# Gate logits of batches 4 to 7 in one step of the unit pipeline

## The edit

The steps `logits` of batches 4 to 7 are taken out of four units, and one step in unit 8 does all four products, one after the other, into the four quarters of one bank. One activation by ScalarE on all 128 partitions takes the bank, where four took 32 partitions each. The early logits of the second feed-forward (batches 0 to 3, in the attention) stay as they were.

```diff
@@ -382,12 +382,12 @@
         TAIL = {0: [("reciprocals", NQ - 1), ("turn", 2), ("normal", 3)],
                 1: [("turn", 3), ("normal", 4)],
                 2: [("scale", NQ - 1), ("turn", 4), ("normal", 5)],
-                3: [("out", B - 1), ("turn", 5), ("logits", 4), ("normal", 6)],
-                4: [("turn", 6), ("logits", 5)],
-                5: [("moments", 8), ("logits", 6), ("root", 8)],
+                3: [("out", B - 1), ("turn", 5), ("normal", 6)],
+                4: [("turn", 6)],
+                5: [("moments", 8), ("root", 8)],
                 6: [("invert", 8), ("normal", 7)],
                 7: [("turn", 7)],
-                8: [("logits", 7), ("largest", 1), ("exp", 1)],
+                8: [("logits", 1), ("largest", 1), ("exp", 1)],
                 9: [("invert_sum", 1), ("probs", 1)],
                 10: [("turn_probs", 1), ("choose", 0)],
                 11: [("choose", 1), ("choose", 2)],
@@ -398,10 +398,10 @@
                  2: [("stats", 7), ("moments", 2), ("root", 2)],
                  3: [("invert", 2), ("normal", 4)],
                  4: [("turn", 4), ("normal", 5)],
-                 5: [("turn", 5), ("logits", 4), ("normal", 6)],
-                 6: [("turn", 6), ("logits", 5), ("normal", 7)],
-                 7: [("turn", 7), ("logits", 6)],
-                 8: [("logits", 7), ("largest", 1), ("exp", 1)],
+                 5: [("turn", 5), ("normal", 6)],
+                 6: [("turn", 6), ("normal", 7)],
+                 7: [("turn", 7)],
+                 8: [("logits", 1), ("largest", 1), ("exp", 1)],
                  9: [("invert_sum", 1), ("probs", 1)],
                  10: [("turn_probs", 1), ("choose", 0)],
                  11: [("choose", 1)],
@@ -430,13 +430,13 @@
                 steps += (TAIL if f else GATE1).get(u, [])
             return steps
 
-        def rows_count(f, b):
-            return b + 1 if f else b + 1 - TPB
+        def rows_count(f, g):
+            return TPB * f + g
 
         UNIT_USES = {"layer1": lambda f, u: [(F[f]["h1_ready"], u + 1)], "layer2": lambda f, u: [(F[f]["relu2_done"], 2 * u + 2)],
                      "layer3": lambda f, u: [(F[f]["l3_drained"], u + 1)], "sums": lambda f, g: [(s_sz, NQ)],
                      "turn": lambda f, b: [(F[f]["x_high"], b + 1)],
-                     "logits": lambda f, b: [(F[f]["lgs_rows"], rows_count(f, b))],
+                     "logits": lambda f, b: [(F[f]["lgs_rows"], rows_count(f, 1))],
                      "out": lambda f, b: [(s_ya, B)],
                      "turn_probs": lambda f, g: [(F[f]["probs_taken"], 1)],
                      "picks": lambda f, g: [(F[f]["wT_ready"], 2), (F[f]["ind_taken"], 1), (F[f]["wsum_done"], 1)]}
@@ -904,7 +904,8 @@
                         elif stage == "turn":
                             turn_x(f, arg, bank)
                         elif stage == "logits":
-                            logits(f, arg, bank)
+                            for b in range(TPB, B):
+                                logits(f, b, bank)
                         elif stage == "out":
                             out_proj(arg, bank)
                         elif stage == "turn_probs":
@@ -1256,6 +1257,10 @@
                 act.wait_ge(s["logits_done"], b + 1)
                 act.activation(GW[f][b // TPB]["lgs"][rows, :], bank[rows, :], ACT.Identity, bias=gbc[rows, 0:1]).then_inc(s["lgs_rows"], 1)
 
+            def later_logits(f, bank):
+                act.wait_ge(F[f]["logits_done"], B)
+                act.activation(GW[f][1]["lgs"], bank, ACT.Identity, bias=gbc[:, 0:1]).then_inc(F[f]["lgs_rows"], 1)
+
             def gate_exp(f, g):
                 s = F[f]
                 act.wait_ge(s["largest"], g + 1)
@@ -1323,7 +1328,7 @@
                                 act.wait_ge(s["x_low"], arg - TPB + 1)
                         take_x(f, arg, unit_pair(f, stage, arg)[:, 0, :])
                     elif stage == "logits":
-                        logit_rows(f, arg, unit_pair(f, stage, arg)[:, 0, :])
+                        later_logits(f, unit_pair(f, stage, arg)[:, 0, :])
                     elif stage == "root":
                         root(arg)
                     elif stage == "exp":
@@ -1601,7 +1606,7 @@
 
             def largest(f, g):
                 s = F[f]
-                dve.wait_ge(s["lgs_rows"], rows_count(f, TPB * g + TPB - 1))
+                dve.wait_ge(s["lgs_rows"], rows_count(f, g))
                 dve.tensor_reduce(gst[:, g, 0:1], GW[f][g]["lgs"], AX.X, ALU.max, negate=True).then_inc(s["largest"], 1)
 
             def inverted_sum(f, g):
```

## The program it belongs to

```python
def ffn(x, gate_w, gate_b, w1, b1, w2, b2, w3, b3):      # E = 8 experts, K = 2
    logits = einsum('bsd,de->bse', x, gate_w) + gate_b
    probs = softmax(logits, axis=1)                       # over the tokens of a batch
    vals, idx = top_k(probs, K)
    h = relu(x @ w1[e] + b1[e]); h = relu(h @ w2[e] + b2[e]); y = relu(h @ w3[e] + b3[e])
    w_tok, ind = sum_k onehot(idx) * vals, max_k onehot(idx)
    v = einsum('ebso,bse->eo', y, w_tok)                  # summed over all batches and tokens
    return einsum('bse,eo->bso', ind, v)

x = x + 0.5 * ffn(layernorm(x))
x = x + attention(layernorm(x))
x = x + 0.5 * ffn(layernorm(x))
```

## Where the time went without the edit

| | before |
|---|---|
| median of 3 runs | 1048.24 us (1047.74 to 1050.06) |
| the profiled execution's own time | 1048.25 us |
| its span | 1045.9 us |
| TensorE matmul busy | 1012.7 us (97%) |
| VectorE busy | 764.6 us (73%) |
| GpSimd busy | 698.1 us (67%) |
| ScalarE busy | 632.6 us (60%) |
| chain that ended last | PE 83%, DVE 10%, issue 2%, ACT 2%, POOL 2% |

### Profiler output for the unedited kernel

How to read it: one execution, slowest core, us unless ns; L and a number is a source line. 1 busy time by engine, 2 the same in 40 slices (tenths; PEclk the granted TensorE clock), 3 DMA queues, 4 the chain that set the end, 5 groups by cost and what they waited for, 6 DMA issues and landing times.

```text
span 1045.9 us, 18729 instructions
## 1 busy us (share of the span) xinstructions
PE 1012.7 (97%) x7156; PEld 659.8 (63%) x7156; DVE 764.6 (73%) x1029; ACT 632.6 (60%) x900; POOL 698.1 (67%) x367
## 2 busy tenths in 40 slices
PE   7899998899999999999999999999999999998996
PEld 6666886446657566556655665745565565776884
DVE  7969998867865676567576577556757636779996
ACT  5695566667754665456365476467746556775554
POOL 4465565766886688488488588756848757565653
PEclk9999999999999999999999999999999999999999
DMA  5720720001100100011001010011000113521612
GB/s 170 243 81 2 244 81 21 1 3 28 37 23 22 43 23 22 23 26 40 22 23 43 8 37 23 22 34 31 22 23 23 42 25 102 181 81 51 205 70 81
DMA packets 30253, 59.62 MB, mean 57 GB/s; under 512 B 10437, under 2 KB 15702, under 8 KB 30166
## 3 DMA queue, kind: packets, MB, share of 16 engines
q1 hardware_dynamic: 30096, 58.41, 18.4%
q10 hardware_dynamic: 70, 0.02, 0.0%
HBM read 55.27 MB, written 2.62 MB: 55 GB/s over the span
## 4 chain that ended last, share of the span: by engine, by line
PE 83%; DVE 10%; issue 2%; ACT 2%; POOL 2%; DMA 0%; DVEq 0%; ACTq 0%; POOLq 0%
PE ring L1047 21%; PE ring L981 6%; PE ring L1059 6%; PE ring L1005 5%; PE ring L1011 5%; PE ring L1009 5%; PE ring L1007 5%; PE ring L751 4%; PE ring L757 4%; PE ring L753 4%; PE ring L1020 3%; PE ring L777 2%; PE ring L775 2%; PE ring L774 2%; DVE ring L1591 2%
## 5 line engine op out<-in xcount | busy, mean ns | idle before, releaser
L1748 DVE TENSOR_REDUCE mx<-ring 128x2 f32<-128x1024 f32 x248 | 290.4, 1226 | 65.5 <-PE ring L981 65.5
L637 POOL TENSOR_TENSOR sum_picksT<-sum_picksT,P_wb 128x1024 f32<-128x1024 f32 x128 | 311.1, 2431 | 18.6 <-POOL sum_picksT L637 0.4
L1371 ACT ACTIVATE P_wb<-ring 128x1024 f32<-128x1024 f32 x256 | 262.3, 1027 | 54.2 <-PE ring L1011 25.1
L637 POOL TENSOR_TENSOR sum_picksT<-P_wb 128x1024 f32<-128x1024 f32 x64 | 167.0, 2609 | 167.9 <-ACT P_wb L1371 167.9
L695 POOL TENSOR_TENSOR R<-t,R 128x512 fp32r<-128x512 f32 x124 | 162.1, 1308 | 123.6 <-ACT R L1162 120.3
L1047 PE MATMUL ring<-P_wb,t 128*32 128x512 f32 x2048 | 228.4, 593 | 0.0
L1047 PEld LDWEIGHTS ring<-P_wb,t 128*32 128x32 f32 x2048 | 74.0, 110 | 138.6 <-issue 119.9
L1383 ACT COPY OZ<-ring 128x512 f32<-128x512 f32 x64 | 37.5, 586 | 157.3 <-PE ring L1047 148.5
L1162 ACT CAST R<-t 128x512 fp32r<-128x512 f32 x124 | 76.9, 620 | 74.3 <-PE ring L757 68.1
L981 PE MATMUL ring<-R 64*128 64x512 f32 x512 | 105.3, 406 | 1.0 <-ACT P_wb L1359 0.7
L1005 PE MATMUL ring<-R 64*128 64x512 f32 x512 | 102.6, 394 | 1.6 <-DVE MR L1753 1.5
(11 more groups left out here) (200 smaller groups left out, 1522.6 us busy)
## 6 DMA issues: line engine op xcount, KB each, us to landing
P_wb<-wd SPq DMA_DIRECT2D x64, 512.0 KB, 5.0
rzb<-rzd SPq DMA_DIRECT2D x64, 256.0 KB, 3.9
xs<-in_L_attn_x SPq DMA_DIRECT2D x8, 256.0 KB, 5.3
zrc<-SZ SPq DMA_DIRECT2D x128, 2.0 KB, 1.7
out<-xs SPq DMA_DIRECT2D x8, 256.0 KB, 2.7
sum_picksT<-in_L_ffn_w SPq DMA_DIRECT2D x2, 512.0 KB, 5.7
MR<-mT SPq DMA_DIRECT2D x62, 4.0 KB
t<-in_L_ffn_w SPq DMA_DIRECT2D x1, 512.0 KB, 7.0
```

What stands on the lines that cost most here:

```text
L637: pool.tensor_tensor(US[:, g % 2, c, :, :], first, PU[:, TPB * c + t, :, :], ALU.add).then_inc(s_ua, 1)
L1371: act.activation(PU[:, u, :, :], ring[slot(("scores", g, u))][:, :, :], ACT.Exp, scale=SCALE).then_inc(s_exp, 1)
L1748: dve.tensor_reduce(mx[:, :, u] if g else mx0_unit[:, u // TPB, :, 0, u % TPB, 0], ring[slot(("max", g, u))][:, :, :], AX.X, ALU.max).then ...
```

## A guess before measuring

The prediction took TensorE to bound the second feed-forward and mainly ScalarE the first: 2.5 + 2.1 - 2 x 0.5 = 3.6 us less, giving 1044.6 us, range 1042.6 to 1046.9.

## On the chip

Run time went down by 0.74%.

| | before | after |
|---|---|---|
| median, beside each other | 1049.15 us (4 runs) | 1041.35 us (4 runs) |
| ratio of the two | | 0.9926, 95% interval 0.9911 to 0.9941 |
| the profiled execution's own time | 1048.25 us | 1040.79 us |
| its span | 1045.9 us | 1038.5 us |

A forecast was written before the change was run, and what follows sets the result against it.

The forecast's parts named there:

- The ring gets three uses fewer, which loosens its waits: PSUM ring in each feed-forward: three uses fewer were said to loosen its waits; no time was given to it.
- TensorE's three steps in the second feed-forward, 2.9 us less 0.4: Second feed-forward: TensorE carries the chain, so three removed logit steps of 0.97 us return 2.5 us.
- The 0.4 us taken off for VectorE and ScalarE: Second feed-forward: 0.4 us of the gain not reached, for VectorE's moments and inversions and a ScalarE normalization.
- ScalarE as the bound of the first feed-forward, 2.1 us: First feed-forward: two ScalarE-bound units give 0.6 us each, the third about 0.9 us by TensorE's step; 2.1 us in all.
- The common step as 0.5 us more in each feed-forward: Unit before the largest logit: four products where one was, between 0.2 and 1.0 us more, taken as 0.5 us.
- The way to a slower end, four products in a row at 2.9 us more for each feed-forward,: Products strictly in a row before the largest logit's wait, first feed-forward returning only 1 us: 1050.5 us; slower had chance 0.06.

## Looking back

### Why the prediction was wrong

**The main cause.** In the three units of the first feed-forward that lost a logit step, and in one of the second, the step laid two loads side by side on the same piece of the unit: its product, 1.17 us of TensorE, and its use of the PSUM ring, by which the next layer 1 waited for ScalarE's ReLU until 1.37 us after layer 3. The change took both away at once. In the first feed-forward the products cut to 8 columns alone gained 0.03 us, the ring uses taken out alone 0.63 us, both gone with three copies left on ScalarE 1.63 us; with the copies gone as well it is 3.10 us. In the second the small products alone gained 0.80 and 0.82 us in the two units without that wait and nothing in the one with it; two of the three ring uses taken out alone gained nothing; all gone, it is 3.50 us, and ScalarE's copies changed nothing there. Together 6.6 us. The measured 7.8 us (6.2 to 9.3) agree with that.

**"The ring gets three uses fewer, which loosens its waits", with no time given to it: this step failed.** The waits for that ReLU in the trace before were two of 0.26 and 0.23 us, so they looked like nothing. They were short because the product covered the rest. With three empty ring uses put into the kernel after in each feed-forward, 2.83 us of the gain were lost in the first and 1.41 in the second. Had the change kept its ring uses, the forecast of 3.6 us would have been too high: 0.27 and 2.09 us is what remained. In the terms of the sum, 3.10 us stand against 2.1 for the first feed-forward, 3.50 against 2.5 for the second, and nothing against the 1.0 taken off for the common step: three times 1.0 us is what lies between 3.6 and 6.6.

**TensorE's three steps in the second feed-forward, 2.9 us less 0.4: right engine, too small.** It was 3.50, and in one of the three units it needed the ring use to go too. Each unit became shorter by 1.16 to 1.18 us, for 0.97 of the product and 0.2 of the layer 1 behind it, whose first two matmuls take 0.66 to 0.68 us after a logit step and 0.47 after a turn without a wait. The 0.4 us taken off for VectorE and ScalarE were not lost. The Trainium skill says on its page "TensorEngine Tiling (Array Packing)", section "Key Properties", that going from one tiling mode to another drains TensorE; the 0.2 us agree with that, though no run here took the change of mode alone. In the kernel before the same two matmuls took 0.70 us behind a turn and a pause of 0.08 us too, so the 0.2 us may also be the price of any break in the row of matmuls.

**ScalarE as the bound of the first feed-forward, 2.1 us: half right.** Leaving out its three copies alone gained 0.30 us, not 2.1, for the product and the ring use each held the unit about as long. Once these were gone, the copies cost 0.61 and 0.88 us when they were put back, in the two units whose turn waits for a normalization, so ScalarE does bound there, but as the last of three.

**The common step as 0.5 us more in each feed-forward: wrong, it is nothing.** Four products take 0.99 us where one took 0.98, and the copy of 128 rows 0.68 us like that of 32. The unit with the common step is no longer than before (in the first feed-forward 5.57 us from VectorE's reduction of unit 8 to that of unit 9, against 5.70). The 1.97 us of the four in the head (ahead of the units), from which the 0.5 was taken, hold waits for ScalarE's copies and a lower clock: granted was 0.70 between 14 and 16 us. At 1.00, in the trace after, the four of the head took 1.84 us, still with the waits; without them the same eight records take 0.99.

**The way to a slower end, four products in a row at 2.9 us more for each feed-forward,** was priced well: forced onto one column group, where they do run in a row, they cost 2.53 and 2.56 us. It did not happen.

### What to carry to other kernels

A wait of 0.26 us can be the rest of one of 1.24 us that work is covering (as at the first of the three units here, with the work taken out and the empty ring use left): before work is taken out in front of a buffer's release, see when that release comes, not how long the engine idled. Where buffers are used in turn, count the uses in a round, since one use more or fewer decides whose drain is waited for. When taking out a step, price its work, its buffer use and its copy together, because each alone may return nothing.

### What the runs showed of the hardware

Four float32 products of 128x32 by 512 columns on four column groups took 0.99 us and on one column group 3.55 us, 3.6 times as long. The Trainium skill gives on "TensorE: Matmul & The Clock Gate", section "Measured speedup vs the span model", 2.38 times for three column tiles; four column tiles alone are not in its table.

In the head, which all these kernels share, TensorE's granted clock between 10 and 20 us was 0.83 in the trace before, 1.00 in the one after, and 0.66 with the products cut to 8 columns. 1.00 is the upper of its two levels, 2.4 GHz, and 0.50 the lower, 1.2 GHz; a share between them is a mixture (windows of the trace; columns: window, its length, busy time of PE, PEld, DVE, ACT and POOL, PEclk, DMA share, GB/s; the three kernels in this order):

```profile
10.00:20.00 10.00, 8.38 (x46) 5.26 (x44) 7.86 (x21) 7.95 (x17) 5.90 (x3) 0.83 0.64 210
```

```profile
10.00:20.00 10.00, 7.94 (x50) 5.19 (x49) 8.00 (x21) 8.91 (x18) 6.58 (x4) 1.00 0.62 204
```

```profile
10.00:20.00 10.00, 9.03 (x41) 5.32 (x39) 6.48 (x19) 6.97 (x15) 6.05 (x4) 0.66 0.61 205
```

The reduction of unit 5 came at 55.32, 54.66 and 56.75 us in them, ahead of anything that differs. That is 2.1 us between the ends, as much as some of the effects above, and why the stretches were read and not the spans. The clock of this one window does not account for the shift: with three copies left out it was 1.00 here and 0.53 between 28 and 30 us, and the reduction came at 56.52 us; with the products in the turn's pair it was 1.00 here and 0.54 between 20 and 22 us, and the reduction came at 54.62 us, the earliest of all. In 0 to 10 us the clock was 1.00 in the three kernels above, with TensorE busy for 7.30, 8.47 and 7.22 us; what made it fall was not tried.
